# Loads in order of need, an identity made on chip, and a shift folded into biases

### What does this kernel compute?

```python
mod = (silu(c) @ wmod).reshape(2, 6, 1, 256)
sa, ca, ga, sb, cb, gb = (mod[:, i] for i in range(6))
ga, gb = (2 * (g >= 0) - 1) * maximum(abs(g), 0.25)      # for g in (ga, gb)
h = layernorm(x) * (1 + ca) + sa
q, k, v = split_heads(h @ W_qkv + b_qkv)
attn = softmax(where(mask, q @ k.T * Dh ** -0.5, -inf))
x = x + ga * ((attn @ v) @ W_proj + b_proj)
h = layernorm(x) * (1 + cb) + sb
x = x + gb * (h @ base_W.T + base_b + shared(h) + top2_of_6_experts(h))
```

### What does the change do?

All large loads are issued by SyncE on one queue, in a new order: the two own pairs, the scale half of the modulation weights, the key weights, the shift half, the query weights, and then the rest as before. The identity and its second copy are made by GpSimd with a memset and a select. The transposed tokens are only scaled (ScalarE, for one half of the own group VectorE); VectorE forms the low part straight from the bank, so that ScalarE's second pass (`hT_whole`) goes. The shift's contribution is computed as a vector: 12 more matmuls of one column multiply it with the query, key and value weights, and the sum is added to the biases. The second own pair is normalised on VectorE instead of ScalarE. The scale columns are computed ahead of the transposes, the shift columns behind the first key projection.

```diff
...
 LNS = LN_FIRST + NPC
+ACT_NORMS = [0, 2]
+DVE_NORMS = [1, 3]
 SPLIT = [1, 0, 2]
...
         pM, pG = pS[0], pA[2]
+        pB = pS[0][:, 2 * HALVES:5 * HALVES]
         silu_row = pS[0][:, P:P + D]
...
         VALS = [(2, 0), (2, 1), (1, 1), (1, 0), (0, 0), (0, 1)]
+        def high_part(g, k):
+            return k + 1 if g == OWNG else HALVES * GROUPS.index(g) + k
         def keyq_bank(kind, m):
...
+            wmod_v = wmod.rearrange("(k p) n -> p k n", p=P)
+            def load_weights(n):
+                sp.dma_start(wqkv_sb[:, :, n * D:(n + 1) * D], wqkv_v[:, :, n * D:(n + 1) * D]).then_inc(ld_w[n], 16)
             load_x(0)
             load_x(1)
-            sp.dma_start(circ_sb[:, 0:P], circ[:, 0:P]).then_inc(ld_ident, 16)
-            sp.dma_start(bqkv_sb[:, :], bqkv).then_inc(ld_bias, 16)
+            sp.dma_start(wmod_sb[:, :, D:2 * D], wmod_v[:, :, D:2 * D]).then_inc(ld_mod, 16)
+            load_weights(1)
+            sp.dma_start(wmod_sb[:, :, 0:D], wmod_v[:, :, 0:D]).then_inc(ld_shift, 16)
+            load_weights(0)
             load_x(2)
-            sp.dma_start(wqkv_sb[:, :, 2 * D:3 * D], wqkv_v[:, :, 2 * D:3 * D]).then_inc(ld_w[2], 16)
+            load_weights(2)
             load_x(3)
             sp.dma_start(wmodT_sb[:, :, :], wmodT.rearrange("(c p) n -> p c n", p=P)).then_inc(ld_modT, 16)
-            for dst, src in ((circ_sb[:, P:2 * P], circ[:, P:2 * P]), (sel_sb[:, :, :], sel), (mask_sb[:, :], mask),
-                             (maskrow_sb[:, :, :], maskrow)):
+            for dst, src in ((sel_sb[:, :, :], sel), (mask_sb[:, :], mask), (maskrow_sb[:, :, :], maskrow)):
                 sp.dma_start(dst, src).then_inc(ld_score, 16)
...
                 step(rstd_of(i, n))
-                pool.wait_ge(nmean_done, i + 1)
+                pool.wait_ge(nmean_done, ACT_NORMS.index(i) + 1)
                 g_.tensor_tensor(nmr[:, i, 0:n], nmean[:, i, 0:n], rstd[:, i, 0:n], ALU.mult).then_inc(nmr_done, 1)
...
             def second_norm(i):
...
                 g_.memset(lora[h][:, :, NG:NG + 1], 1.0).then_inc(const_done, 1)
+            step(g_.memset(circ_sb[:, :], 1.0))
+            g_.affine_select(circ_sb[:, :].rearrange("p (n j) -> p n j", n=2), circ_sb[:, :].rearrange(
+                "p (n j) -> p n j", n=2), [[0, 2], [-1, P]], ALU.is_equal, 0.0, base=0, channel_multiplier=1)\
+                .then_inc(circ_done, 1)
             pool.wait_ge(const_done, 3 + PARTS)
             own_norm(0)
-            own_norm(1)
+            other_norm(1)
             weights_rest(SPLIT[0])
...
-            def load_weights(n):
-                act.dma_start(wqkv_sb[:, :, n * D:(n + 1) * D], wqkv_v[:, :, n * D:(n + 1) * D]).then_inc(ld_w[n], 16)
             def normalise_own(i):
...
                 first, n = LN_SLOTS[i]
-                act.wait_ge(nmr_done, i + 1)
+                act.wait_ge(nmr_done, ACT_NORMS.index(i) + 1)
                 for t in range(n):
...
-            def hT_part(g):
+            def hT_part(g, last=HALVES):
...
                 act.wait_ge(modT_done, 1)
-                for k in range(HALVES):
+                for k in range(last):
                     act.wait_ge(hT_full, HALVES * GROUPS.index(g) + k + 1)
-                    s.activation(hT_hi[:, k, g * CW:(g + 1) * CW], pT[k][:, :], ACT.Identity,
-                                 bias=modT[:, 0, 0, k:k + 1], scale=modT[:, 0, 1, k:k + 1]).then_inc(hi_done, 1)
-            def hT_whole(g):
-                for k in range(HALVES):
-                    s.activation(pT[k][:, :], pT[k][:, :], ACT.Identity,
-                                 bias=modT[:, 0, 0, k:k + 1], scale=modT[:, 0, 1, k:k + 1]).then_inc(whole_done, 1)
+                    s.activation(hT_hi[:, k, g * CW:(g + 1) * CW], pT[k][:, :], ACT.Copy,
+                                 scale=modT[:, 0, 1, k:k + 1]).then_inc(hi_done, 1)
             def weights_hi(n):
...
             def keys_out(g):
-                act.wait_ge(ld_bias, 16)
+                act.wait_ge(bias_done, 1)
                 for m in range(HALVES):
                     dst = keys_own[:, m, PAD:PAD + CW] if g == OWNG else keys_back[:, m, g * CW:(g + 1) * CW]
-                    keyq_out("K", g, m, dst, bqkv_sb[:, HALVES + m:HALVES + m + 1])
+                    keyq_out("K", g, m, dst, bias_sb[:, HALVES + m:HALVES + m + 1])
             def queries_copy():
...
                 for m in range(HALVES):
-                    keyq_out("Q", OWNG, m, queriesT[:, m, :], bqkv_sb[:, m:m + 1])
+                    keyq_out("Q", OWNG, m, queriesT[:, m, :], bias_sb[:, m:m + 1])
             def queries_biased():
...
                 for m in range(HALVES):
-                    s.activation(pO[m], pO[m], ACT.Identity, bias=bqkv_sb[:, m:m + 1]).then_inc(queries_done, 1)
+                    s.activation(pO[m], pO[m], ACT.Identity, bias=bias_sb[:, m:m + 1]).then_inc(queries_done, 1)
             def gates_out():
...
                     s.activation(attnT[i][:, k, :], pW[i][:, k * w:(k + 1) * w], ACT.Identity,
-                                 bias=bqkv_sb[:, 2 * HALVES + k:2 * HALVES + k + 1]).then_inc(attnT_done, 1)
+                                 bias=bias_sb[:, 2 * HALVES + k:2 * HALVES + k + 1]).then_inc(attnT_done, 1)
             def h2T_out(i):
...
             act.dma_start(cT_sb[:, :], cT).then_inc(ld_c, 16)
-            act.dma_start(wmod_sb[:, :, :], wmod.rearrange("(k p) n -> p k n", p=P)).then_inc(ld_mod, 16)
-            load_weights(1)
-            load_weights(0)
+            act.dma_start(bqkv_sb[:, :], bqkv).then_inc(ld_bias, 16)
             act.wait_ge(ld_c, 16)
...
             normalise_own(0)
-            normalise_own(1)
             weights_hi(1)
-            hT_part(2)
+            hT_part(OWNG, 1)
             weights_hi(0)
-            hT_whole(2)
             weights_hi(2)
...
             hT_part(1)
-            hT_whole(1)
             queries_biased()
...
             hT_part(0)
-            hT_whole(0)
             values_out(2, 1)
...
             def normalise_slots(i):
                 first, n = LN_SLOTS[i]
-                dve.wait_ge(rstd_done, 1)
+                dve.wait_ge(rstd_done, DVE_NORMS.index(i) + 1)
                 normalise(i, xhat[:, first:first + n, :], xs[:, first:first + n, :], n).then_inc(xhat_last, 1)
...
             def negated_means(i):
...
+            def own_hi():
+                k = HALVES - 1
+                dve.wait_ge(hT_full, k + 1)
+                v.tensor_scalar(hT_hi[:, k, OWNG * CW:(OWNG + 1) * CW], pT[k][:, :], modT[:, 0, 1, k:k + 1], None,
+                                ALU.mult).then_inc(hi_own, 1)
             def hT_rest(g):
...
                 for k in range(HALVES):
-                    dve.wait_ge(whole_done, HALVES * GROUPS.index(g) + k + 1)
+                    if g == OWNG and k == HALVES - 1:
+                        dve.wait_ge(hi_own, 1)
+                    else:
+                        dve.wait_ge(hi_done, high_part(g, k))
                     at = slice(g * CW, (g + 1) * CW)
-                    v.tensor_tensor(hT_lo[:, k, at], pT[k][:, :], hT_hi[:, k, at], ALU.subtract).then_inc(lo_done, 1)
+                    v.scalar_tensor_tensor(hT_lo[:, k, at], pT[k][:, :], modT[:, 0, 1, k:k + 1], hT_hi[:, k, at],
+                                           ALU.mult, ALU.subtract).then_inc(lo_done, 1)
             def silu_column():
...
-            def shift_scale():
+            def scale_column():
                 dve.wait_ge(mod_full, 1)
-                v.tensor_copy(modT[:, 0, 0, :], pM[:, 0:HALVES])
                 v.tensor_scalar(modT[:, 0, 1, :], pM[:, HALVES:2 * HALVES], 1.0, None, ALU.add).then_inc(modT_done, 1)
+                dve.wait_ge(modT_done, 1)
+            def shift_column():
+                dve.wait_ge(shift_full, 1)
+                v.tensor_copy(shiftc[:, :], pM[:, 0:HALVES]).then_inc(shift_done, 1)
+            def biases():
+                dve.wait_ge(bias_full, 1)
+                dve.wait_ge(ld_bias, 16)
+                v.tensor_tensor(bias_sb[:, :], pB, bqkv_sb[:, :], ALU.add).then_inc(bias_done, 1)
             def modulation_sums(first, last):
...
             def second_norm(i):
-                dve.wait_ge(rstd_done, i + 2)
+                dve.wait_ge(rstd_done, len(DVE_NORMS) + i + 1)
                 normalise(LN_FIRST + i, xhat2[i], x1[i], PIECES[i][2]).then_inc(xhat2_done, 1)
...
             def router_front(h):
...
             negated_means(0)
+            stats_slots(1)
             silu_column()
-            stats_slots(1)
-            negated_means(1)
             silu_wide()
-            shift_scale()
+            scale_column()
+            normalise_slots(1)
+            own_hi()
+            hT_rest(OWNG)
+            shift_column()
             stats_slots(2)
             negated_means(2)
-            hT_rest(2)
+            biases()
             stats_slots(3)
...
-            def shift_scale():
+            def modulation_columns(ready, first):
```

(53 more changed lines are left out.)

### What did one profiled run look like?

How to read it: one execution, slowest core, us unless ns; L and a number is a source line. 1 busy time by engine, 2 the same in 40 slices (tenths; PEclk the granted TensorE clock), 3 DMA queues, 4 the chain that set the end, 5 groups by cost and what they waited for, 6 DMA issues and landing times.

```text
span 80.7 us, 1365 instructions; the slowest of 8 cores (76.5 to 80.7 us)
## 1 busy us (share of the span) xinstructions
PE 70.8 (88%) x481; PEld 55.1 (68%) x482; DVE 53.3 (66%) x158; ACT 33.3 (41%) x63; POOL 42.0 (52%) x56
## 2 busy tenths in 40 slices
PE   4994099799999999999999999999999969999910
PEld 1331099578889779647676699869989947688700
DVE  1055300749860793999996909999996396889540
ACT  0613270499679999550522351300030335262200
POOL 2005523069807919949900399639999993400000
PEclk9999755557999999999999999999999999999999
DMA  0989999995410000000000000000000000000060
GB/s 4 187 141 261 301 335 312 288 317 199 117 44 5 0 12 0 0 4 0 8 0 0 0 0 0 0 0 8 0 0 4 0 0 0 0 0 8 7 226 30
DMA packets 5274, 5.69 MB, mean 70 GB/s; under 512 B 1161, under 2 KB 4370, under 8 KB 5266
## 3 DMA queue, kind: packets, MB, share of 16 engines
q1 hardware_dynamic: 4306, 4.54, 19.6%
q10 hardware_dynamic: 960, 1.05, 5.0%
HBM read 5.06 MB, written 0.52 MB: 69 GB/s over the span
## 4 chain that ended last, share of the span: by engine, by line
PE 31%; DVE 19%; POOL 18%; DMA 11%; issue 9%; ACT 6%; SPq 1%; POOLq 1%; DVEq 0%; ACTq 0%
POOL prod L364 11%; DMA circ_sb<-in_circ 11%; DVE prod L655 9%; PE pA L909 8%; PE pS L850 4%; PE pQ L909 4%; POOL xs L342 3%; ACT hT_hi L434 3%; PE pQ L1052 2%; PE pA L874 2%; PE pS L948 2%; PE pQ L1065 2%; POOL prod L372 2%; DVE xhat L575 2%; ACT keys_back L414 2%
## 5 line engine op out<-in xcount | busy, mean ns | idle before, releaser
L364 POOL TENSOR_TENSOR prod<-probs,vals 128x512 f32<-128x512 f32 x8 | 8.8, 1121 | 7.2 <-DVE probs L683 7.2
L697 DVE TENSOR_TENSOR prod<-pS,vals 128x512 f32<-128x512 f32 x15 | 9.1, 683 | 0.0
L357 POOL TENSOR_TENSOR prod<-queriesT,keys_back 128x512 f32<-128x512 f32 (+1 forms) x6 | 7.1, 1202 | 3.0 <-ACT keys_back L414 3.0
L655 DVE TENSOR_TENSOR prod<-pQ,keys_own 128x512 f32<-128x512 f32 x14 | 8.5, 682 | 0.0
L1009 PE MATMUL pQ<-circ_sb,prod 128*128 128x128 f32 x66 | 8.1, 275 | 0.0
L312 POOL TENSOR_TENSOR vareps<-mv,lnc 128x2 f32<-128x2 f32 (+2 forms) x7 | 1.4, 205 | 12.5 <-DVE mv L570 12.5
L1009 PEld LDWEIGHTS pQ<-circ_sb,prod 128*128 128x128 f32 x66 | 7.4, 142 | 0.4 <-DVE prod L697 0.2
L599 DVE TENSOR_TENSOR hT_lo<-pA,hT_hi 128x512 fp32r<-128x512 f32 x6 | 4.1, 692 | 5.2 <-ACT pA L440 5.2
L567 DVE BATCH_NORM_STATS2 bn<-xs 128x6 f32<-128x256 f32 x12 | 4.3, 413 | 4.6 <-DMA xs<-in_x 4.6
L357 POOL TENSOR_TENSOR prod<-queriesT,keys_own 128x512 f32<-128x512 f32 (+1 forms) x5 | 5.8, 1178 | 2.4 <-ACT queriesT L414 2.4
L840 PE MATMUL pS<-warm_sb 128*128 128x512 bf16 x16 | 5.8, 544 | 1.2 <-DVE warm_sb L785 1.2
(11 more groups left out here) (145 smaller groups left out, 174.9 us busy)
## 6 DMA issues: line engine op xcount, KB each, us to landing
xs<-in_x SPq DMA_DIRECT2D x2, 512.0 KB, 10.8
wmodT_sb<-in_wmodT SPq DMA_DIRECT2D x1, 1024.0 KB, 14.1
xs<-in_x SPq DMA_DIRECT2D x2, 256.0 KB, 5.2
wmod_sb<-in_wmod ACTq DMA_DIRECT2D x1, 512.0 KB, 7.9
wqkv_sb<-in_wqkv ACTq DMA_DIRECT2D x2, 256.0 KB, 10.2
wqkv_sb<-in_wqkv SPq DMA_DIRECT2D x1, 256.0 KB, 10.8
wproj_sb<-in_wproj SPq DMA_DIRECT2D x1, 256.0 KB
wbase_sb<-in_wbase SPq DMA_DIRECT2D x1, 256.0 KB
```

Source lines behind the costliest of these rows:

```text
L357: ins = g_.tensor_tensor(dst[:, :, a:b], queriesT[:, :, h * PW + a:h * PW + b], keys, ALU.mult)
L364: g_.tensor_tensor(prod[h][k][:, :].rearrange("p (a d) -> p a d", d=DH), probs[h][:, k, :].unsqueeze(2).broadcast_to([P, PH, DH]), values_ ...
L655: v.tensor_tensor(prod[h][k][:, :].rearrange("p (a t) -> p a t", a=HALVES), pQ[:, :, h * PW:(h + 1) * PW], keys, ALU.mult).then_inc(qkv_do ...
L697: v.tensor_tensor(prod[h][k][:, :].rearrange("p (a d) -> p a d", d=DH), pr.unsqueeze(2).broadcast_to([P, PH, DH]), values_at(h, k), ALU.mult)\
```

### How fast was the old version?

| | before |
|---|---|
| time, median of 3 runs (lowest to highest) | 82.43 us (81.14 to 82.48) |
| the profiled execution's own time | 82.5 us |
| its span on the slowest core, core 0 | 80.7 us |
| spans of cores 1 to 7 | 76.5, 78.2, 76.9, 77.5, 78.7, 77.7, 78.8 us |
| mean granted TensorE clock, cores 0 to 7 | 0.937, 0.978, 0.956, 1.0, 0.977, 0.957, 0.956, 0.956 |
| busy on core 0: TensorE, VectorE, GpSimd, ScalarE | 70.8, 53.3, 42.0, 33.3 us |
| DMA: moved in all, mean | 5.69 MB, 70 GB/s |

### Faster or slower?

Change in run time: +5.8%.

| | before | after |
|---|---|---|
| time, median (lowest to highest), 4 runs each | 82.25 us (81.14 to 82.48) | 86.64 us (86.31 to 87.43) |
| ratio to before, 95% interval | | 1.058 (1.049 to 1.066) |
| the profiled execution's own time | 82.5 us | 86.31 us |
| spans of cores 0 to 7 | 80.7, 76.5, 78.2, 76.9, 77.5, 78.7, 77.7, 78.8 | 82.2, 76.9, 77.6, 84.6, 79.9, 77.8, 83.3, 79.3 us |
| mean granted clock, cores 0 to 7 | 0.937, 0.978, 0.956, 1.0, 0.977, 0.957, 0.956, 0.956 | 0.917, 0.978, 0.978, 0.899, 0.957, 0.978, 0.907, 0.947 |

What follows compares the result with a forecast made beforehand. A chain up to the attention products, hung on the identity's load on the slowest core, sets the time: 5.3 - 2.1 + 0.65 = 3.85 us off there; span 77.2 instead of 80.7 gives 82.4 - 3.5, about 79.0 us, range 77.4 to 81.0.

Steps and rivals of the forecast that it cites:

- The identity is off the chain: Start of the kernel: the identity's load, landing at 10.2 us on the slowest core, no longer delays the first key projection.
- The first projection at about 10.8 us on every core: First key projection starts at about 10.8 us: 5.3 us earlier on the slowest core, 0.9 on core 1.
- The bias columns at 1.26 us: Behind the first key projection: 12 new bias columns cost 12/16 of 1.68 us, so 1.26 us.
- my allowance of 4.0 us: Behind the first projection: half the modulation columns plus the bias columns cost about 4.0 us if the clock is low.
- The clock taken as given: Work behind the first projection priced at 2.1 us (0.84 plus 1.26); about 4.0 us if the clock is low there.
- The sum for the slowest core: Whole span, slowest core: 5.3 - 2.1 + 0.65 = 3.85 us off, near 76.9 us.
- a rival, at 84 us: Later loads, low clock through columns and projections: start gains 2 us, 4.0 go back; slower by over 2% had 0.07.
- A late start is carried to the end in full: First projection to kernel end: starts of 16.13 and 11.69 us went with spans of 80.7 and 76.5 us.
- 0.65 us for ScalarE's second pass over the tokens: Later on the chain: ScalarE's second pass over the transposed tokens goes, saving 0.65 us.

### Why was the prediction wrong?

The main cause of the 4.4 us lost is the block of one-column matmuls that multiplies the shift with the projection weights. It stands in the middle of TensorE's chain, runs at half clock (1.2 instead of 2.4 GHz) on the slow cores, where it takes 4.91 us (2.57 at full clock), and the clock stays at half, or falls to half, behind it, so that the projections behind it are slow too. With the block left out (and the shift's part of the biases with it) the kernel took 80.97 us instead of 86.64; with the block alone added to the kernel before it took 86.70 instead of 82.29. With full matmuls of the same length in its place it took 83.24: of the 5.7 us about 3.4 are the clock, in the block and behind it, and 2.3 are what a block of this length costs even so. The idle gaps ahead of the block have a part in it: with the block kept and 11 full matmuls put into TensorE's gaps ahead of it the kernel took 82.22 us. So most of the loss needs both, the block and the idle gaps ahead of it: to take either away wins 4.4 us or more.

- **The identity is off the chain: right.** GpSimd made it by 1.9 us, where its load had ended at 10.2 us on the slowest core.
- **The first projection at about 10.8 us on every core: right for most, not for the slowest.** It came at 10.30 to 11.24 us on five cores and at 11.58, 11.64 and 12.22 on the three where VectorE's two normalisations took 1.68 us instead of 0.74. The last is core 3, the slowest after the change; the scale's weights landed there at 7.5 us. The core that ends last is the one on which this goes badly, and I had worked with the usual one.
- **The bias columns at 1.26 us, 12/16 of the 1.68 us of the modulation columns: the wrong step, by a factor of two before the clock is counted.** I set 12 matmuls of the program against 16 records of the profile. The modulation columns are 8 matmuls in the program and 16 records; the 12 of the bias are 24 records. They took 2.57 us at full clock and 4.91 at half. Even my allowance of 4.0 us for all the work put behind the projection at low clock fell short: the shift columns (the other half of the modulation columns) and the bias columns took 1.50 + 4.91 = 6.4 us on core 3. The Trainium skill's page "TensorE: Matmul & The Clock Gate", section "LDWEIGHTS (loading the stationary operand)", says that a weight load takes the time of its number of columns, 107 ns for 128 by its formula. The trace agrees at full clock: 2.57 us for 24 records is 107 ns each, with a single moving column. At half clock the measurement decides: 4.91 us is 205 ns each.
- **The clock taken as given: the step that failed worst.** The sum for the slowest core priced the work behind the projection at 2.1 us, its price at full clock, although the columns had run at half clock on that very core (3.21 us for 16 records). A clock low through the columns and the projections was named only as a rival, at 84 us, and nothing was set down for what new work does to the clock behind it. In fact the stretch at half clock of the slowest core grew from 10.2 to 17.1 us, while the first projection came 3.9 us earlier. The same page, section "What's actually happening", says that the clock is set by how busy the array has been lately. The falls at 10 to 11.5 us agree: TensorE was recorded at work for 1.52 of 3.5 us ahead of one of them, and with the gaps filled by 11 full matmuls no core fell before 15 us. "Busy" by the profile's count does not settle it, though: with 24 one-column matmuls back to back the engine was recorded busy for all of 2.5 us, and the clock fell right behind them. So it went on all five cores that had come to them at full clock: it fell within the block on two and up to 0.6 us behind it on three (15.5 to 17.3 us), and with full matmuls of the same length in their place it fell on none of the three that came to them at full clock, nor on the other five once theirs was back. It is no fixed rule: with the gaps filled three cores ran the same block and kept the clock, and with the block left out one core fell at 17.8 us all the same.
- **A late start is carried to the end in full, so an early one will be too: half right.** Without the bias columns the slowest core started its first projection 3.9 us earlier than before and ended group 1's keys only 28.81 - 28.37 = 0.4 us earlier. It ran 9.5 us of the stretch between at half clock instead of 3.2, and the shift's columns took 1.50 us there. What starts early, into a low clock, runs at half speed.
- **0.65 us for ScalarE's second pass over the tokens: right in kind, too small.** From the end of group 1's projection to the products of the scores it took 33.41 - 28.81 = 4.6 us before and 37.24 - 33.96 = 3.3 after, a gain of 1.3 us: the second pass (0.65 us) is gone, and one of ScalarE's scalings stands on the chain (0.70) where two did (1.34).
- **On the slowest core the sum closes:** start 3.9 us earlier, chain on TensorE 9.1 us longer, what follows 1.3 us shorter: 3.8 us later, with spans of 80.7 and 84.6.

Open is why one core falls early and another with nearly the same work does not: after the change cores 0, 3 and 6 fell at about 11 us and core 4 did not before 16.4. It is no property of these cores: in the four runs after the change 3, 5, 6 and 6 of the eight had a mean clock of 0.92 or less. With the block left out, and TensorE's work the same up to there, seven cores fell by 11.5 us in the profile, while in each of two other runs four of the eight had a mean clock of 0.99 or more. No run took that apart. Why one-column matmuls in f32 go with a fall and full ones in bf16 do not is open too. The new load order and the division of the normalisation were not tried by themselves either; all that the runs show is that the change without its bias columns is about 2% faster than the kernel before (ratio 0.980, 0.976 to 0.985).

### What carries over to other kernels?

Price one-column matmuls by their records in the profile and not by the matmuls of the program, and at half clock as well as at full, since each took as long as a load of 128 columns of weights. Small matmuls in the middle of TensorE's chain can also cost what the clock does behind them, the more so where idle gaps lie ahead of them: look at the granted clock ahead of, in and behind the block on every core, since the time is that of the unluckiest of eight. Where gaps cannot be closed, filling them is worth a trial: here 11 full matmuls more took 4.4 us off. An earlier start is worth its full length only if the work that it starts runs at full clock.

### What did the hardware show that I had not expected?

The same VectorE instruction, the normalisation of 128x256 into `xhat` (L581), took 0.41 us on one core and 1.36 us on another. The line's view on core 1 and on core 3 after the change (durations min/median/max in ns, then first and last start):

```profile
L581 DVE TENSOR_SCALAR xhat<-xs,mv,rstd x2: 405/408/411, 8.1 to 8.5; 128x256 f32<-128x256 f32 x2
```

```profile
L581 DVE TENSOR_SCALAR xhat<-xs,mv,rstd x2: 415/885/1355, 8.9 to 9.3; 128x256 f32<-128x256 f32 x2
```

On core 3 GpSimd's subtraction for the low part of the weights ran beside it, as the timeline shows:

```profile
8.93 1.68 DVE L581 TENSOR_SCALAR xhat<-xs,mv,rstd 128x256 f32<-128x256 f32 x2
9.09 1.38 POOL L366 TENSOR_TENSOR wqkv_lo<-wqkv_sb,wqkv_hi 128x512 fp32r<-128x512 f32 x1 [1.32 <-ACT wqkv_hi L459]
```

The slow one ended just behind GpSimd's (10.61 and 10.47 us). On cores 3, 4 and 6 GpSimd began before the first or the second of the two normalisations did, and the two took 1.68 us; on the five others, where it began after both had started, they took 0.73 to 0.74. The Trainium skill's "GPSIMD Engine Reference", section "1. Specifications", says that GpSimd shares its SBUF interfaces with VectorE, with contention where a VectorE instruction runs in a 2-port mode or has two SBUF inputs. These three cores agree with a contention of this kind; in what mode the normalisation ran the trace does not show, and no run here moved GpSimd's instruction away to prove it. Moving the normalisation to VectorE set it beside that instruction, and on three of eight cores the two normalisations took 0.95 us longer than on the others.
